# The order of work in the token-sorting block, PE's register loads and SyncE's plane loads of a fused mixture-of-experts layer

## The chip, the cores and the metric

The kernel runs on one core of a Trainium2 chip. The metric is the device time of one execution in microseconds (us). The engines are TensorE (PE, matrix products; PEld is its weight load), VectorE (DVE), ScalarE (ACT), GpSimd (POOL) and SyncE (SP), which issues most of the DMAs. Each runs its own program in order; they meet at semaphores.

## The reference

A stack of two gated layers over x (16 batches of 128 tokens of 256 channels). Each layer adds a gated attention and a gated feed-forward part. The change touches the last part alone, the mixture of experts:

```python
x2 = rmsnorm(hid, ln2_w).reshape(-1, h)
logits = x2 @ gate_w.T
probs = jax.nn.softmax(logits, axis=-1)
top_w, top_i = jax.lax.top_k(probs, TOPK)              # 4 of 16 experts
top_w = top_w / jnp.sum(top_w, axis=-1, keepdims=True)
wfull = jnp.sum(jax.nn.one_hot(top_i, E, dtype=x2.dtype) * top_w[..., None], axis=1)
gu = jnp.einsum('th,eih->tei', x2, w1)
g, u = (gu[..., :I], gu[..., I:])                      # I = 176
act = jax.nn.silu(g) * u
down = jnp.einsum('tei,ehi->teh', act, w2)
routed = jnp.einsum('te,teh->th', wfull, down)
sgu = x2 @ sh_gu_w.T
sg, su = (sgu[..., :SHI], sgu[..., SHI:])              # SHI = 352
shared = jax.nn.silu(sg) * su @ sh_down_w.T
return hid + (routed + shared).reshape(b, s, h)
...
x = x + jnp.tanh(g_ffn[1]) * _L1_ffn_ref(...)
```

## The kernel before

The mixture of experts has two stages, both written engine by engine with hand-set semaphores, so that the order of the code on an engine is the order in which it runs.

**The sorting block** (`sort_and_share`, some 1530 to 1637 us of the span) finds out which token goes to which expert, and computes the shared expert meanwhile. The 16 batches are eight pairs. The normalised rows of pairs 4 to 7 still have to be transposed: PE does it (`turn`), ACT and DVE split the result into a high and a low part (`high_x`, `rest_x`). `score(m)` computes the expert logits of pair m. DVE takes the logits out of the PSUM bank `e_l`, subtracts the maximum, ACT takes the exponential, DVE finds the four largest of each token (`chosen`) and the routing weights (`rows`, semaphore `meta_ready`). PE counts the tokens of each expert (`tally`), and DVE turns the counts into places (the count chain, from L2996). From there on each token's lane in the table of slots is located (`locate`, `find`), the table of slots is made (`identify`), and tables of where each expert ends (`mw_etab`). Between these steps lie twelve units t of the shared expert: PE `gates_and_values(t)`, ACT `gates(t)` (silu), DVE `hidden(t)`, ACT `round_hid(t)`, DVE `rest_hid(t)`, PE `down(t)`. And between these again the 16 experts' gate and up weights are made ready for the loop: SP loads them raw into three buffers (`first.load`, tile `mw_raw`, 352 KB each), ACT makes the high part (`split_hi`, L2540, in the units that `HIGH` lists), POOL or DVE the low part (`split_lo`, L2545). When a low part is done, the buffer may be loaded anew (`first.drained`). At the end POOL gathers the rows of the first slot tiles by indirect DMA (L2535).

**The loop** (`routed_experts`, some 1637 to 1867 us) goes over NT = 79 tiles of 128 slots, sorted by expert. PE turns the gathered rows (L3256), multiplies with the weights of the tile's expert (L3287 to L3289, at an address held in a register that PE loads from `mw_etab`, two tables for up to 16 tiles at a time), turns the hidden rows (L3297) and multiplies with the down weights (L3308). POOL scatters each tile's result to the tensor `slot_results`, in which each token has four places ("planes" 0 to 3, one for each of its experts), and gathers the rows of later tiles. Semaphores `sent` count the scatters.

**The end.** A plane of four batches is 512 KB; there are four groups of batches with four planes each. SP waits until `sent` says that all results of a plane are there (the numbers are in `until`), and loads this plane for all four groups (`load_plane`). DVE adds the planes of groups 0 to 2 to x, group by group and within it in the order of loading (L3380), PE sums those of the last five batches in PSUM (L3325, L3332). SP stores the four groups (L3174).

Of the kernel before, what the change touches and what calls it, by code (L numbers as in the profile page):

```python
# [2553 lines left out]
def sort_and_share(nc, stack, x_sb, ident, first, early, consts, gate, slots, filled):  # L2554
# [62 lines left out]
    n_ps = l_ps[:, 0, 0, :]  # L2617
    f_bank = l_ps[:, :, :, :].rearrange("p b a e -> p (b a e)")
# [17 lines left out]
    TALLY, LOCATE = 3, 3  # L2636
    ACT_LANES = [b for b in range(BATCHES) if b % GB != 0]
    FREE = {6: 1, 7: 2, 8: 2, 9: 3, 10: GROUPS, 11: GROUPS, 12: GROUPS, 13: GROUPS}
    HIGH = {2: (2, 3), 3: (4, 5), 4: (6,), 7: (7,), 8: (8,), 10: (9,)}
# [78 lines left out]
    def tensor(pe):  # L2718
# [9 lines left out]
        def score(m):  # L2728
            after(pe, x_lo, m - TURNS[0] + 1)
            for b in range(2 * m, 2 * m + 2):  # L2730
                tok = slice(P * (b % GB), P * (b % GB) + P)
                for k in range(KT):
                    pe.matmul(l_ps[:, b, :, :], xT[:, b // GB, 0, k, tok], gw[:, k, :, :], start=(k == 0), stop=False)  # L2733
                    mm = pe.matmul(l_ps[:, b, :, :], xT[:, b // GB, 1, k, tok], gw[:, k, :, :], start=False,
                                   stop=(k == KT - 1))
# [47 lines left out]
        for m in range(4):  # L2783
            score(m)
        turn(0)
        turn(1)
        gates_and_values(0)
        turn(2)
        turn(3)
        for m in TURNS:  # L2790
            score(m)
        for t in range(1, UNITS_S + 1):
            if t < UNITS_S:
                gates_and_values(t)
            if LOCATE < t <= LOCATE + GROUPS:
# [7 lines left out]
            if t == TALLY - 1:  # L2803
                tally()
# [4 lines left out]
    def scalar(act):  # L2809
# [65 lines left out]
    def vector(dve):  # L2875
# [75 lines left out]
        dve.scalar_tensor_tensor(var[:, :], var[:, :], 1e-6, mv[:, :, 1], ALU.add, ALU.add).then_inc(var_ready, 1)  # L2951
        dve.wait_ge(rstd_ready, 1)
        for b in range(GB):
# [3 lines left out]
        rest_x(0)  # L2957
        rest_x(1)
        hidden(0)
        rest_x(2)  # L2960
        rest_x(3)
        rest_hid(0)

        dve.wait_ge(l_psum, 1)
        chained(dve.tensor_copy(logits[:, :, :], l_ps[:, :, 0, :]))
        chained(dve.tensor_tensor(logits[:, :, :], logits[:, :, :], l_ps[:, :, 1, :], ALU.add))
        chained(dve.tensor_reduce(mx[:, :], logits[:, :, :], AX.X, ALU.max))
        dve.tensor_tensor(sh[:, :, :], logits[:, :, :], mx[:, :].unsqueeze(2).broadcast_to([P, BATCHES, EXPERTS]),
                          ALU.subtract).then_inc(shifted, 1)
        dve.wait_ge(exp_ready, 1)  # L2970
        dve.wait_ge(consts_set, 4)
        for b in range(BATCHES):
            ins = dve.max(top[:, b, :], e[:, b, 0:EXPERTS])
        chained(ins)

        chained(dve.tensor_reduce(den[:, :], top[:, :, 0:TOPK], AX.X, ALU.add))
        chained(dve.memset(top[:, :, TOPK:8], -1.0))
        for b in range(BATCHES):

            ins = dve.match_replace(rep[:, b, :], top[:, b, :], e[:, b, :], -2.0)  # L2980
        chained(ins)
        dve.tensor_scalar(chosen[:, :, :], rep[:, :, 0:EXPERTS], -1.5, None, ALU.is_lt).then_inc(chosen_ready, 1)
        hidden(1)
# [8 lines left out]
        hidden(2)  # L2992
        rest_hid(1)
# [57 lines left out]
        for t in range(2, UNITS_S):  # L3051
            rounds = LOCATE <= t < LOCATE + GROUPS
            if t > 2:
                hidden(t)
# [3 lines left out]
            if t > 2:  # L3058
                rest_hid(t - 1)
# [41 lines left out]
def routed_experts(nc, stack, x_sb, ident, first, big, sort, before, slots, results, out):  # L3101
# [63 lines left out]
    def sync(sp):  # L3165
# [92 lines left out]

    def turn_ahead(pe):
        pe.wait_ge(sort.ids_ready, 1)  # L3260
# [4 lines left out]
    def tensor(pe):  # L3265
        def gates_and_values(t):
            if t == 0:
                pe.wait_ge(sort.table_own, sort.tables_made)
# [3 lines left out]
            if t % BATCH_LOAD == 0:  # L3272
                n = min(BATCH_LOAD, NT - t)
                for row, table, top in ((0, at_gu, 2 * W_COLS), (1, at_d, D_COLS)):
                    _, got = nc.values_load_multi_w_load_instructions(
                        first.etab[0:1, row, t:t + n], engines=(mybir.EngineType.PE,), min_val=0,
                        max_val=top * (EXPERTS - 1),
                        skip_runtime_bounds_check_because="a count of at most fifteen ends times the block width")
                    for k in range(n):
                        table[t + k] = got[k]  # L3280
# [297 lines left out]
```

## Time and profile before

| | |
|---|---|
| median of 3 runs | 1879.87 us (1875.16 to 1882.75) |
| the profiled execution | 1886.2 us |
| its span (first to last instruction) | 1884.4 us |
| mean granted PE clock in it | 0.946 |
| busy share of PE, DVE, ACT, POOL | 92%, 61%, 52%, 28% |
| sorting block, loop, end | about 1530 to 1637, 1637 to 1867, 1867 to 1884 us |

The shares are means over the whole span, in which the two stages of the change are the last 350 us. Times in the views below count from the span's start. In a row of a time-ordered view the bracket says how long the engine stood idle ahead of the instruction and what ended it.

### The profile page before, as it was taken

What the parts mean: (1) busy time and instruction counts of PE and PEld (TensorE: products, weight loads), DVE (VectorE), ACT (ScalarE), POOL (GpSimd) and SP (SyncE); (2) the same over time, 40 slices, a digit from 0 to 9 for tenths busy, and PEclk for the clock granted to TensorE, in tenths of its full rate; (3) what the DMA queues carried; (4) which work ended last, traced back from release to release, by engine and by line L of the source; (5) the groups of instructions that cost most, each with busy time, mean ns of one, the idle gap of its engine ahead of it and who ended that gap; (6) DMA issues with size and microseconds to landing.
All of it is one profiled execution on the core that took longest, in us unless ns stands there. A gap on an engine that the chain in (4) does not pass through costs nothing. (4 is left out here: it accounts for less than half of the span.)

```text
span 1884.4 us, 34334 instructions
## 1 busy us (share of the span) xinstructions
PE 1732.6 (92%) x11713; PEld 1457.5 (77%) x11722; DVE 1149.5 (61%) x2605; ACT 981.1 (52%) x2535; POOL 518.6 (28%) x570
## 2 busy tenths in 40 slices
PE   7999996897699999999999999999999987698887
PEld 6666663656588888888888888888888886587775
DVE  6688883897656656556566655555555658433334
ACT  2588874695345545445456444444454447244442
POOL 4133322243311111111122111111112112556663
PEclk7799996998899999999999999999999988799898
DMA  4111122202100100100000021001000033423346
GB/s 150 58 36 36 36 81 61 89 1 93 49 13 1 46 12 13 46 1 28 29 12 23 12 61 34 13 13 34 1 13 1 1 91 117 122 78 109 98 133 219
DMA packets 48915, 97.39 MB, mean 52 GB/s; under 512 B 7466, under 2 KB 29146, under 8 KB 47764
## 3 DMA queue, kind: packets, MB, share of 16 engines
q1 hardware_dynamic: 40023, 72.44, 12.7%
q0 software_dynamic: 7584, 21.37, 3.8%
q8 instruction: 103, 1.69, 0.4%
q10 hardware_dynamic: 1144, 1.40, 0.2%
q14 instruction: 61, 0.50, 0.1%
HBM read 73.85 MB, written 20.97 MB: 50 GB/s over the span
## 5 line engine op out<-in xcount | busy, mean ns | idle before, releaser
L2050 POOL TENSOR_TENSOR hold_wq<-hold_wq,ca_rsum 128x512 f32<-128x512 f32 x128 | 133.5, 1043 | 814.7 <-DVE ca_rsum L2290 814.7
L1906 ACT ACTIVATE hold_wq<-hold_wq,ca_nb,ca_evens 128x128 f32<-128x128 f32 x256 | 123.8, 485 | 226.5 <-DVE ca_nb L2285 226.5
L1906 ACT ACTIVATE hold_wq<-hold_wq,ca_nb,c_rqs 128x128 f32<-128x128 f32 x256 | 123.8, 485 | 226.4 <-DVE ca_nb L2285 226.4
L712 DVE TENSOR_REDUCE a_mx<-a_s 128x2 f32<-128x512 f32 x256 | 164.9, 681 | 41.7 <-PE a_s L584 38.9
L503 ACT ACTIVATE a_prob<-a_s 128x512 f32<-128x512 f32 x256 | 146.9, 602 | 59.4 <-PE a_s L604 58.3
L2066 PE MATMUL ca_qk<-early_x,ca_wqkv_h 128*128 128x512 f32 x384 | 161.5, 421 | 11.3 <-DVE ca_wqkv_l L2235 11.3
L2068 PE MATMUL ca_qk<-early_x,ca_wqkv_l 128*128 128x512 f32 x384 | 152.3, 397 | 0.0
L2067 PE MATMUL ca_qk<-early_x,ca_wqkv_h 128*128 128x512 f32 x384 | 151.6, 395 | 0.0
L2187 PE MATMUL ca_acc<-ca_wo_h,ca_oT_h 128*128 128x256 f32 x512 | 145.7, 285 | 0.0
L2189 PE MATMUL ca_acc<-ca_wo_h,ca_oT_l 128*128 128x256 f32 x512 | 144.9, 283 | 0.0
L2188 PE MATMUL ca_acc<-ca_wo_l,ca_oT_h 128*128 128x256 f32 x512 | 144.9, 283 | 0.0
L2109 PE MATMUL ca_s<-ca_qk 128*128 128x128 f32 x1024 | 135.7, 275 | 7.5 <-issue 7.5
L2128 PE MATMUL ca_oT<-hold_wq,ca_values 128*128 128x128 f32 x1024 | 135.7, 276 | 0.0
L2109 PEld LDWEIGHTS ca_s<-ca_qk 128*128 128x128 f32 x1024 | 125.7, 192 | 9.3 <-issue 9.1
L2290 DVE RECIPROCAL ca_rsum<-ca_sums 128x4 f32<-128x4 f32 x128 | 22.8, 178 | 168.9 <-ACT hold_wq L1906 168.9
L2128 PEld LDWEIGHTS ca_oT<-hold_wq,ca_values 128*128 128x128 f32 x1024 | 124.9, 192 | 0.0
L2280 DVE TENSOR_TENSOR hold_wq<-ca_s,hold_wk 128x512 f32<-128x512 f32 x128 | 88.1, 688 | 53.7 <-PE ca_s L2109 53.0
L604 PE MATMUL a_s<-a_qs,a_ks 32*128 32x256 f32 x512 | 99.7, 350 | 10.1 <-ACT a_prob L503 9.0
L3308 PE MATMUL e_acc<-mw_down,t_hTs 88*128 x316 | 88.2, 404 | 18.4 <-ACT t_hTs L3236 9.4
L2297 DVE SCALAR_TENSOR_TENSOR ca_oT_l<-ca_oT,ca_bv,ca_oT_h 128x512 fp32r<-128x512 f32 x64 | 48.1, 751 | 92.6 <-ACT ca_oT_h L1920 92.6
L2187 PEld LDWEIGHTS ca_acc<-ca_wo_h,ca_oT_h 128*128 128x128 f32 x512 | 97.9, 191 | 5.5 <-DVE ca_oT_l L2299 0.2
L2188 PEld LDWEIGHTS ca_acc<-ca_wo_l,ca_oT_h 128*128 128x128 f32 x512 | 97.7, 191 | 4.9
(491 smaller groups left out, 4907.8 us busy)
## 6 DMA issues: line engine op xcount, KB each, us to landing
early_big<-slot_results SPq DMA_DIRECT2D x16, 512.0 KB, 5.3
mw_raw<-in_d_expert_w SPq DMA_DIRECT2D x12, 352.0 KB, 4.8
a_heads<-a_osb SPq DMA_DIRECT2D x124, 32.0 KB
a_wraw<-a_heads SPq DMA_DIRECT2D x31, 128.0 KB, 2.1
mw_down<-in_d_expert_d SPq DMA_DIRECT2D x1, 2816.0 KB
token_rows<-early_rows SPq DMA_DIRECT2D x1, 2176.0 KB
hold_wk<-in_c_wkT SPq DMA_DIRECT2D x1, 2064.0 KB
hold_wq<-in_c_wqT SPq DMA_DIRECT2D x1, 2064.0 KB
```

What stands on the lines that cost most here:

```text
L503: act.activation(prob[:, w % PR, :, :], s2_bank(w)[:, :, :], ACT.Exp, scale=1.0 / A_ROOT)\
L712: dve.tensor_reduce(mx[:, b % 2, :, h], s1_bank(b, u)[:, :, :], AX.X, ALU.max)\
L1906: ins = act.activation(prob[:, p, b, :], prob[:, p, b, :], ACT.Exp, bias=nb[:, p, b:b + 1], scale=row_scale[layer][:, r:r + 1], accum_out= ...
L2050: pool.tensor_tensor(prob[:, k % 2, :, :], prob[:, k % 2, :, :], rsum[:, k % 2, :].unsqueeze(2).broadcast_to([P, GB, TOKENS]), ALU.mult)\
L2066: pe.matmul(out, ah, bh, start=start, stop=False)
L2067: pe.matmul(out, ah, bl, start=False, stop=False)
L2068: return pe.matmul(out, al, bh, start=False, stop=stop)
L2109: mm = pe.matmul(s_ps[:, b, :], qk[:, p, 0, tok], qk[:, p, 1, tok], start=True, stop=True)
L2128: mm = pe.matmul(oT_ps[:, b, :], v[:, g_ % 2, b, c], pT[:, p, b, :], start=True, stop=True)
L2187: pe.matmul(acc[:, b, :], ah, bh, start=(h == 0 and b % 2 == 0), stop=False, skip_group_check=True)
L2188: pe.matmul(acc[:, b, :], ah, bl, start=False, stop=False, skip_group_check=True)
L2189: mm = pe.matmul(acc[:, b, :], al, bh, start=False, stop=(h == 3), skip_group_check=True)
```

## The change

Six things are moved; no arithmetic is added or left out.

1. PE opens the block with `turn(0)` and `turn(1)`, then scores pairs 0 and 1, turns 2 and 3, scores the rest, and computes the gates of unit 0 last. The scores of the last four batches go to another bank (`e_c`).
2. DVE chooses in two parts (`weigh` and `choose`, twelve batches, then four). `hidden(0)` and `hidden(1)` lie behind the choice, `hidden(2)` and `rest_hid(1)` behind the count chain. `tally` stands ahead of `down(0)` and waits for both parts.
3. ACT rounds all four turned pairs first and takes up the gates of unit 0 behind the exponentials; experts 3 to 6 are split in other units (`HIGH`).
4. SP issues the loads of experts 3 and 4 ahead of the wait for the routing weights and of the store of the token rows.
5. PE's two register table loads for the first 16 tiles (`load_ends(0)`) stand at the beginning of `turn_ahead`, ahead of the first transposes of gathered rows; they stood in `gates_and_values(0)` of the loop, behind the wait for the last weights.
6. SP waits for the landing of each plane load before it issues the next, except in the last round.

```diff
@@ sort_and_share, SP
         sp.dma_start(first.down[:, :], first.w2).then_inc(first.ld_d, 16)
+        for n in range(RAW_BUFS, RAW_BUFS + 2):
+            first.drained(sp, n - RAW_BUFS)
+            first.load(sp, n)
         sp.wait_ge(meta_ready, 1)
...
-        for n in range(RAW_BUFS, LATE):
+        for n in range(RAW_BUFS + 2, LATE):
@@ PE
-            if m == PAIRS - 1:
+            if GB * LAST in (2 * m + 2, 2 * m + 2 - GB):
                 mm.then_inc(l_psum, 1)
...
-            pe.wait_ge(chosen_ready, 1)
+            pe.wait_ge(chosen_ready, len(BATCHES_OF))
...
-        for m in range(4):
-            score(m)
         turn(0)
         turn(1)
-        gates_and_values(0)
+        score(0)
+        score(1)
         turn(2)
         turn(3)
-        for m in TURNS:
+        for m in range(2, PAIRS):
             score(m)
+        gates_and_values(0)
         for t in range(1, UNITS_S + 1):
             if t < UNITS_S:
                 gates_and_values(t)
+            if t == 1:
+                tally()
...
-            if t == TALLY - 1:
-                tally()
@@ ACT
-    HIGH = {2: (2, 3), 3: (4, 5), 4: (6,), 7: (7,), 8: (8,), 10: (9,)}
+    HIGH = {2: (2, 3), 3: (4,), 4: (5, 6), 7: (7,), 8: (8,), 10: (9,)}
...
-        high_x(0)
-        high_x(1)
-        gates(0)
-        high_x(2)
-        high_x(3)
-        round_hid(0)
+        for i in range(len(TURNS)):
+            high_x(i)
...
-        act.wait_ge(shifted, 1)
-        act.activation(e[:, :, 0:EXPERTS], sh[:, :, :], ACT.Exp).then_inc(exp_ready, 1)
+        for n, (a, z) in enumerate(BATCHES_OF):
+            act.wait_ge(shifted, n + 1)
+            act.activation(e[:, a:z, 0:EXPERTS], sh[:, a:z, :], ACT.Exp).then_inc(exp_ready, 1)
         act.wait_ge(ld_t, 16)
         act.activation(first.tg[:, :], g[:, :], ACT.Tanh).then_inc(tanh_ready, 1)
+        gates(0)
         for t in range(1, UNITS_S):
             gates(t)
-            if t >= 2:
-                round_hid(t - 1)
+            round_hid(t - 1)
@@ DVE
+        weigh(0)
         dve.wait_ge(consts_set, 4)
...
+        choose(0)
+        weigh(1)
+        choose(1)
+        hidden(0)
...
-        hidden(2)
-        rest_hid(1)
+        hidden(1)
+        rest_hid(0)
         dve.wait_ge(n_psum, 1)
@@ routed_experts, SP
             for n in range(GROUPS):
-                load_plane(sp, n, PLANES - 1 - j)
+                k = PLANES - 1 - j
+                load_plane(sp, n, k)
+                if j < PLANES - 1:
+                    sp.wait_ge(planes_in[PLANES * n + k], 16)
@@ PE
+    def load_ends(t):
+        n = min(BATCH_LOAD, NT - t)
+        for row, table, top in ((0, at_gu, 2 * W_COLS), (1, at_d, D_COLS)):
+            _, got = nc.values_load_multi_w_load_instructions(
+                first.etab[0:1, row, t:t + n], engines=(mybir.EngineType.PE,), min_val=0,
+                max_val=top * (EXPERTS - 1),
...
     def turn_ahead(pe):
+        pe.wait_ge(sort.table_own, sort.tables_made)
+        load_ends(0)
         pe.wait_ge(sort.ids_ready, 1)
```

On SP, from the start of the sorting block on, the order was the following (`mw_raw` and `mw_loose` are raw expert weights, `mw_down` all down weights, `token_rows` the stored rows):

```order
L2657 DMA e_cons<-in_d_consts 128x192
L2658 DMA e_steps<-in_d_consts 128x624
L2659 DMA e_g<-in_g_ffn 128x1
L2505 DMA mw_raw<-in_d_expert_w 128x704 x3
L2662 DMA mw_down<-in_d_expert_d 88x8192
L2665 DMA token_rows<-early_rows 128x4x1088
L2505 DMA mw_raw<-in_d_expert_w 128x704 x8
L2505 DMA mw_loose<-in_d_expert_w 128x704 x4
L2505 DMA mw_raw<-in_d_expert_w 128x704
```

In the changed kernel, at the same place of SP:

```order
L2660 DMA e_cons<-in_d_consts 128x192
L2661 DMA e_steps<-in_d_consts 128x624
L2662 DMA e_g<-in_g_ffn 128x1
L2505 DMA mw_raw<-in_d_expert_w 128x704 x3
L2665 DMA mw_down<-in_d_expert_d 88x8192
L2505 DMA mw_raw<-in_d_expert_w 128x704 x2
L2671 DMA token_rows<-early_rows 128x4x1088
L2505 DMA mw_raw<-in_d_expert_w 128x704 x6
L2505 DMA mw_loose<-in_d_expert_w 128x704 x4
L2505 DMA mw_raw<-in_d_expert_w 128x704
```

Two of the eight loads that stood behind the store of the token rows now stand ahead of it.

On DVE, where the logits are taken out and the four experts of each token chosen, the order was this (`e_top` holds the largest values, `early_silu` and `hid_l` are of the shared expert):

```order
L2965 COPY e_logits<-e_l 128x256
L2966 TENSOR_TENSOR e_logits<-e_logits,e_l 128x256
L2967 TENSOR_REDUCE e_mx<-e_logits 128x16
L2968 TENSOR_TENSOR e_sh<-e_logits,e_mx 128x256
L2973 MAX e_top<-e_e 128x8 x16
L2976 TENSOR_REDUCE e_den<-e_top 128x16
L2977 MEMSET e_top 128x16x4
L2980 MATCH_REPLACE e_rep<-e_top,e_e 128x20 x16
L2982 TENSOR_SCALAR e_chosen<-e_rep 128x256
L2895 TENSOR_TENSOR early_silu<-early_silu,e_u 118x512
L2984 RECIPROCAL e_rden<-e_den 128x16
```

In the changed kernel DVE has there, from the second instruction of the first part's choice to the end of the second part's:

```order
L2982 TENSOR_REDUCE e_den<-e_top 128x12
L2983 MEMSET e_top 128x12x4
L2986 MATCH_REPLACE e_rep<-e_top,e_e 128x20 x12
L2988 TENSOR_SCALAR e_chosen<-e_rep 128x192
L2969 COPY e_logits<-e_c 128x64
L2970 TENSOR_TENSOR e_logits<-e_logits,e_c 128x64
L2971 TENSOR_REDUCE e_mx<-e_logits 128x4
L2972 TENSOR_TENSOR e_sh<-e_logits,e_mx 128x64
L2979 MAX e_top<-e_e 128x8 x4
L2982 TENSOR_REDUCE e_den<-e_top 128x4
L2983 MEMSET e_top 128x4x4
L2986 MATCH_REPLACE e_rep<-e_top,e_e 128x20 x4
```

The one pass over 16 batches has become one over 12 and one over 4, the second on another bank.

On SP, where the planes are loaded, the order was this, with the semaphores that SP waits for in brackets (`t_sent2` and `t_sent3` are two of the counts of scattered results; the other two have other names):

```order
L3161 DMA early_big<-slot_results 128x1024 [waits t_sent2,t_sent3,b_bb_r,a_vT_blank]
L3161 DMA early_big<-slot_results 128x1024 x3
L3161 DMA early_big<-slot_results 128x1024 [waits t_sent2,t_sent3,b_bb_r,a_vT_blank]
L3161 DMA early_big<-slot_results 128x1024 x3
L3161 DMA early_big<-slot_results 128x1024 [waits t_sent2,t_sent3,b_bb_r,a_vT_blank]
L3161 DMA early_big<-slot_results 128x1024 x3
L3161 DMA early_big<-slot_results 128x1024 [waits t_sent2,t_sent3,b_bb_r,a_vT_blank]
L3161 DMA early_big<-slot_results 128x1024 x3
```

In the changed kernel, in the second half of the planes (the first half is like it):

```order
L3171 DMA early_big<-slot_results 128x1024 [waits t_sent2,b_bb_r,t_sent3,a_vT_blank,t_planes_in3_2]
L3171 DMA early_big<-slot_results 128x1024 [waits t_planes_in0_1]
L3171 DMA early_big<-slot_results 128x1024 [waits t_planes_in1_1]
L3171 DMA early_big<-slot_results 128x1024 [waits t_planes_in2_1]
L3171 DMA early_big<-slot_results 128x1024 [waits t_sent2,b_bb_r,t_sent3,a_vT_blank,t_planes_in3_1]
L3171 DMA early_big<-slot_results 128x1024 x3
```

Each load now has a wait on the one before; only the last three have none.

## Rows read from the trace of the kernel before

**Rows 1.** ACT in time order: start, us, line, op, out<-in, [idle <-releaser]

```profile
1565.47 0.79 ACT L2540 ACTIVATE early_big<-mw_raw 128x704 fp32r<-128x704 f32 x1 [8.92 <-DMA mw_raw<-in_d_expert_w]
1566.16 0.58 ACT L2819 ACTIVATE early_silu<-e_g 118x512 f32<-118x512 f32 x1
```

**Rows 2.** DVE in order of time, same columns, 1547 to 1568

```profile
1547.00 0.43 DVE L2965 COPY e_logits<-e_l 128x256 f32<-128x256 f32 x1 [1.40 <-PE e_l L2734]
...
1557.07 1.82 DVE L2900 TENSOR_TENSOR hid_l<-early_silu,hid_h 118x512 fp32r<-118x512 f32 x1
...
1558.81 0.16 DVE L2996 TENSOR_SCALAR e_count<-e_l 128x16 f32<-128x16 f32 x1
...
1563.98 0.20 DVE L3017 TENSOR_SCALAR e_back<-e_lane_of 128x64 f32<-128x64 f32 x1
...
1566.83 0.69 DVE L2895 TENSOR_TENSOR early_silu<-early_silu,e_u 118x512 f32<-118x512 f32 x1 [2.66 <-ACT early_silu L2819]
```

**Rows 3.** Busy us by stretch: length, PE, PEld, DVE, ACT, POOL; clock, DMA, GB/s

```profile
1620.00:1637.00 17.00, 2.94 (x13) 2.63 (x12) 8.12 (x17) 5.63 (x10) 7.97 (x8) 0.57 0.36 96
1637.00:1822.00 185.00, 162.19 (x900) 143.78 (x901) 61.44 (x265) 76.56 (x255) 113.12 (x114) 0.93 0.30 92
```

**Rows 4.** PE in order of time, end of the sorting block and first tiles

```profile
1622.54 0.58 PE L2711 MATMUL e_acc<-early_d_h,hid_h 116*128 116x256 f32 x1 [2.52 <-issue]
...
1637.03 0.66 PE L3287 MATMUL e_u<-early_big,t_xh 128*128 x1 [11.56 <-issue]
...
1648.05 1.13 PE L3308 MATMUL e_acc<-mw_down,t_hTs 88*128 x4 [2.00 <-ACT t_hTs L3236]
```

**Rows 5.** Waits of PE, 1820 to 1868: us in total, times, longest

```profile
PE e_l L3256 <- DMA mw_raw<-token_rows,mw_ids: 7.3, 3, 4.9
```

**Rows 6.** SP's issues of planes, all sixteen and the last four

```profile
1822.93 36.17 SPq L3161 DMA_DIRECT2D early_big<-slot_results  x16
...
1856.50 2.60 SPq L3161 DMA_DIRECT2D early_big<-slot_results  x4
```

**Rows 7.** DVE in order of time, behind the loop's last tile

```profile
1862.31 14.77 DVE L3380 TENSOR_TENSOR x_sb<-x_sb,early_big 128x1024 f32<-128x1024 f32 x12
```

**Rows 8.** Score matmuls (L2733 alone) by stretch: length, PE, PEld, clock, DMA, GB/s

```profile
1530.10:1537.20 7.10, 5.92 (x16) 5.28 (x16) 0.50 0.75 224
1543.20:1546.80 3.60, 3.56 (x16) 3.07 (x16) 1.00 0.65 146
```

**Rows 9.** POOL in order of time: weight splits and a loop gather

```profile
1545.91 3.34 POOL L2545 TENSOR_TENSOR early_big<-mw_raw,early_big 128x704 fp32r<-128x704 f32 x2 [11.44 <-ACT early_big L2540]
...
1556.63 1.71 POOL L2545 TENSOR_TENSOR early_big<-mw_raw,early_big 128x704 fp32r<-128x704 f32 x1 [7.39 <-ACT early_big L2540]
...
1644.59 0.94 POOL L2535 DMA_INDIRECT mw_loose<-token_rows,mw_ids  x1 [0.30 <-issue]
```

**Rows 10.** SP in order of time, sorting block

```profile
1556.59 0.39 SPq L2665 DMA_DIRECT2D token_rows<-early_rows  x1
1557.02 3.11 SPq L2505 DMA_DIRECT2D mw_raw<-in_d_expert_w  x3
```

**Rows 11.** PE's table loads, 1600 to 1650: ns min/median/max, first/last start

```profile
L3275 PEldq TENSOR_LOAD <-mw_etab x2: 1128/1213/1298, 1634.4 to 1635.7; - x2
```

**Rows 12.** ACT in order of time, last of block and first tiles

```profile
1628.25 0.38 ACT L3219 ACTIVATE t_xh<-e_l 128x256 fp32r<-128x256 f32 x1 [6.50 <-remote]
...
1647.33 0.32 ACT L3225 ACTIVATE t_silu<-e_u 128x176 f32<-128x176 f32 x1 [3.93 <-PE e_g L3289]
```

**Rows 13.** SP in order of time around 1130: a lone 512 KB load

```profile
1129.95 0.35 SPq L1830 DMA_DIRECT2D cw_raw_vo<-in_d_wo  x1
```

**Rows 14.** DMA rate in 40 slices of 1129.9 to 1133.9

```profile
GB/s 0 0 164 0 0 0 0 0 0 0 82 82 123 164 82 123 246 287 164 164 205 164 246 369 369 369 369 328 164 369 205 164 205 164 0 41 0 0 0 0
```

**Rows 15.** Stores of the result (L3174), from issue to landing

```profile
DMA to landing us min/median/max: 2.9/3.0/3.4
```

**Rows 16.** Plane loads (L3161), from issue to landing

```profile
DMA to landing us min/median/max: 4.5/5.3/6.1
```

More of the change, by code:

```diff
@@ L2617, in sort_and_share @@
     n_ps = l_ps[:, 0, 0, :]
+    late_ps = c_ps[:, :, :].rearrange("p (b a) e -> p b a e", a=2)
+    score_ps = (l_ps, late_ps)
     f_bank = l_ps[:, :, :, :].rearrange("p b a e -> p (b a e)")
@@ L2634, in sort_and_share @@
     table_own, marks_ready = s.sem("table_own"), s.sem("marks_ready")
-    TALLY, LOCATE = 3, 3
+    LOCATE = 3
+    BATCHES_OF = ((0, GB * LAST), (GB * LAST, BATCHES))
     ACT_LANES = [b for b in range(BATCHES) if b % GB != 0]
     FREE = {6: 1, 7: 2, 8: 2, 9: 3, 10: GROUPS, 11: GROUPS, 12: GROUPS, 13: GROUPS}
-    HIGH = {2: (2, 3), 3: (4, 5), 4: (6,), 7: (7,), 8: (8,), 10: (9,)}
+    HIGH = {2: (2, 3), 3: (4,), 4: (5, 6), 7: (7,), 8: (8,), 10: (9,)}
     TABLES = {8: (0,), 9: (1, 2), 10: (3,)}
@@ L2729, in score @@
             after(pe, x_lo, m - TURNS[0] + 1)
+            ps = score_ps[2 * m // (GB * LAST)]
             for b in range(2 * m, 2 * m + 2):
@@ L2732, in score @@
                 for k in range(KT):
-                    pe.matmul(l_ps[:, b, :, :], xT[:, b // GB, 0, k, tok], gw[:, k, :, :], start=(k == 0), stop=False)
-                    mm = pe.matmul(l_ps[:, b, :, :], xT[:, b // GB, 1, k, tok], gw[:, k, :, :], start=False,
+                    pe.matmul(ps[:, b, :, :], xT[:, b // GB, 0, k, tok], gw[:, k, :, :], start=(k == 0), stop=False)
+                    mm = pe.matmul(ps[:, b, :, :], xT[:, b // GB, 1, k, tok], gw[:, k, :, :], start=False,
                                    stop=(k == KT - 1))
-            if m == PAIRS - 1:
+            if GB * LAST in (2 * m + 2, 2 * m + 2 - GB):
                 mm.then_inc(l_psum, 1)
@@ L2951, in vector @@
         dve.scalar_tensor_tensor(var[:, :], var[:, :], 1e-6, mv[:, :, 1], ALU.add, ALU.add).then_inc(var_ready, 1)
+        rest_x(0)
+        rest_x(1)
         dve.wait_ge(rstd_ready, 1)
@@ L2956, in vector @@
                                      ALU.mult, ALU.mult).then_inc(xn_ready, 1)
-        rest_x(0)
-        rest_x(1)
-        hidden(0)
         rest_x(2)
         rest_x(3)
[L2962 to L2969, printed above, removed]
@@ L2970, in vector @@
-        dve.wait_ge(exp_ready, 1)
-        dve.wait_ge(consts_set, 4)
[L2972 to L2982, printed above, removed]
@@ L2983, in vector, with weigh @@
-        hidden(1)
+        def weigh(n):
+            a, z = BATCHES_OF[n]
+            dve.wait_ge(l_psum, n + 1)
+            chained(dve.tensor_copy(logits[:, a:z, :], score_ps[n][:, a:z, 0, :]))
+            chained(dve.tensor_tensor(logits[:, a:z, :], logits[:, a:z, :], score_ps[n][:, a:z, 1, :], ALU.add))
+            chained(dve.tensor_reduce(mx[:, a:z], logits[:, a:z, :], AX.X, ALU.max))
+            dve.tensor_tensor(sh[:, a:z, :], logits[:, a:z, :], mx[:, a:z].unsqueeze(2).broadcast_to([P, z - a, EXPERTS]),
+                              ALU.subtract).then_inc(shifted, 1)
@@ new lines, in choose @@
+        def choose(n):
+            a, z = BATCHES_OF[n]
+            dve.wait_ge(exp_ready, n + 1)
+            for b in range(a, z):
+                ins = dve.max(top[:, b, :], e[:, b, 0:EXPERTS])
+            chained(ins)
+            chained(dve.tensor_reduce(den[:, a:z], top[:, a:z, 0:TOPK], AX.X, ALU.add))
+            chained(dve.memset(top[:, a:z, TOPK:8], -1.0))
+            for b in range(a, z):
+                ins = dve.match_replace(rep[:, b, :], top[:, b, :], e[:, b, :], -2.0)
+            chained(ins)
+            dve.tensor_scalar(chosen[:, a:z, :], rep[:, a:z, 0:EXPERTS], -1.5, None, ALU.is_lt).then_inc(chosen_ready, 1)
@@ L3052, in vector @@
             rounds = LOCATE <= t < LOCATE + GROUPS
-            if t > 2:
-                hidden(t)
+            hidden(t)
             if rounds:
@@ L3057, in vector @@
                 locate(GB * (t - LOCATE) + 1)
-            if t > 2:
-                rest_hid(t - 1)
+            rest_hid(t - 1)
             if rounds:
@@ L3257, in turn_x @@
         mm.then_inc(xT_psum, 1)
+    def load_ends(t):
[4 more added lines that the diff above has]
+                max_val=top * (EXPERTS - 1),
+                skip_runtime_bounds_check_because="a count of at most fifteen ends times the block width")
+            for k in range(n):
+                table[t + k] = got[k]
     def turn_ahead(pe):
+        pe.wait_ge(sort.table_own, sort.tables_made)
+        load_ends(0)
         pe.wait_ge(sort.ids_ready, 1)
@@ L3267, in gates_and_values @@
             if t == 0:
-                pe.wait_ge(sort.table_own, sort.tables_made)
                 pe.wait_ge(sort.hid_lo, sort.units)
@@ L3271, in gates_and_values @@
                 pe.wait_ge(first.w_last, EXPERTS - LOWERED)
[L3272 to L3280, printed above, removed]
+            if t and t % BATCH_LOAD == 0:
+                load_ends(t)
             pe.wait_ge(x_lo, t + 1)
```

## The prediction

> **What bounds the kernel now.** Three views were read in this order: busy time by stage, the waits at each stage's end, and the queue of SyncE (SP) beside them. The change touches the last 350 us alone, so the rest of the span is taken as fixed. The reader is to see three places there that are not bound by TensorE's (PE) arithmetic. First, inside the sorting block ScalarE (ACT) stands 8.92 us for the raw weights of expert 3 and calls the next gates only at 1566.16 [rows 1], while VectorE (DVE), which feeds it, has nothing to do for 2.66 us before 1566.83 [rows 2]. Second, between block and loop PE is busy 2.94 of 17 us [rows 3], and its first loop matmul comes after 11.56 us of waiting that no semaphore explains [rows 4]. Third, at the loop's end PE waits 7.3 us in three pieces for gathered rows [rows 5]; these are the moments at which SP has four 512 KB planes on the way at once. In the loop's middle PE is the limit (162.19 of 185 us [rows 3]). The end of the span hangs on planes: SP issues the first four at 1822.93 and the last four at 1856.50, 33.6 us later [rows 6], and DVE adds twelve planes without a gap from 1862.31 to 1877.08 (14.77 us, 1.23 each) [rows 7]; from there to the span's end, 1884.4, are 7.3 us of last stores.
>
> **Scores and choice in two parts.** No arithmetic goes, it is reordered. Scoring eight batches takes a stretch of 7.1 us at a granted clock of 0.50 (one of its two lines is busy for 5.92 of it) and 3.6 us (3.56) at 1.00 [rows 8]. All sixteen are scored at 1546.8 before, since the gates of unit 0 lie between the halves. Now they follow turns and scores; I take the lower clock throughout, because the first stretch had nothing but such small matmuls and ran at 0.50. Then twelve batches cost 12/8 x 7.1 = 10.7 us, and with some 3.4 us for the turns and their rounding (estimate) they are done at about 1544.6, all sixteen at about 1548. DVE's chain, which began at 1547.00, begins some 2.4 us sooner with twelve batches. It then has six short instructions twice (0.1 to 0.4 us each, about 1 us in all), each time with a wait for ACT's exponentials. As many pieces of the shared expert as before stand ahead of the count chain, two hidden and one rest_hid. But rest_hid ran beside a split on GpSimd (POOL), from 1556.63 to 1558.34 [rows 9], and took 1.82 us where such a piece takes 0.69 [rows 2]; this split has no work at that time now, so 1.1 us go. Of 2.4 + 1.1 - 1 I get the count chain begun at about 1556.5 instead of 1558.81 [rows 2].
>
> **Weight loads ahead of the store.** SP issued experts 3, 4 and 5 from 1557.02 on, behind the wait for the routing weights and the store of the token rows (2.1 MB) that stands right ahead of them [rows 10]. Two of them now go once POOL has split experts 0 and 1, at 1549.25 [rows 9], nearly 8 us sooner, so the 8.92 us stall on ACT goes. That is not a gain of 8.92 us: late next is DVE. Its count chain ran from 1558.81 to 1564.18 [rows 2]; from 1556.5 it ends near 1561.9, and the hidden and rest_hid pieces behind it (0.68 and about 0.7) must end before the next gates: near 1563.3 against 1566.16, 2.9 us less. Against it stand the two splits of POOL (1.71 each [rows 9]) that now fall beside the count chain: a hit costs about the 1.1 us of rest_hid above, so zero to two of them, 0 to 2.3 us. In favour stands a lighter ACT in the next units, up to 1 us. All later units, the slot search and the gathers follow in a fixed order, so what unit 3 gains goes through to the loop: **-2.4 us**, between 0 and -5.
>
> **Register loads.** PE's two table loads (1.1 and 1.3 us [rows 11]) start at 1634.4 and the first loop matmul comes at 1637.03 [rows 4]; now they stand ahead of the first transposes of gathered rows. What hides them there is PE's idle time of 2.52 us before the shared expert's last product at 1622.54 [rows 4]; without it that product would end 2.4 us later, near 1628, and ACT's next piece came at 1628.25 anyway [rows 12]. At most 2.7 us are saved. But the gathers on POOL run until 1645.5 [rows 9], and ACT gets its next piece of work only at 1647.33, after 3.93 us of waiting [rows 12]; PE idles 2.00 us and resumes at 1648.05 [rows 4]. A start 2.7 us sooner makes this idle time longer by about as much. I take **-0.3 us**, between 0 and -2.7.
>
> **Planes one after another.** Twelve of the sixteen plane loads now wait for the landing of the one before. The trace of before has no lone plane in this stretch, so the price L of one link is bounded. From below: a lone load of the same size and rows elsewhere, issued at 1129.95 [rows 13], still moves bytes 3.45 us after its issue [rows 14], in the 36th of 40 slices of 0.1 us; stores of this size land in 2.9 to 3.4 us [rows 15], and they go the other way. From above: planes four at a time land in 4.5 to 6.1 us, 5.3 in the median [rows 16]. The lone load is nearest; some tenths go to the landing being seen and to the next issue, some to the gathers beside it: L = 4.15 us. Twelve links are 49.8 us where the four groups before started within 33.6. The next late is the last group: its first plane lands 4.5 us later, and DVE then has nine adds left (the last of the first group of batches, four each of two others), 9 x 1.23 = 11.1 us, because it takes the groups in order; then about 7.0 us to the span's end. From the first issue that is 49.8 + 4.5 + 11.1 + 7.0 = 72.4 us; before it was 1884.4 - 1822.93 = 61.5. **+10.9 us.** The 7.3 us of waits on gathers at PE [rows 5] go, and PE leaves its loop sooner, but this gains nothing: the adds wait for SP's chain, which starts when results are there and then runs on its own time. Every 0.1 us in L is 1.2 us at the end.
>
> By the Trainium skill (DMA: Bandwidth & Descriptors, Anatomy of one DMA) a DMA costs a fixed 2.0 us or so, most of it the wait for the last byte's receipt, plus its bytes over 436 GB/s; it gives the fit for the GpSimd path. For a plane that would be about 3.2 us (an estimate from that page), so twelve links 38.4. The trace differs, with bytes still moving 3.45 us after the issue [rows 14].
>
> **Sum.** -2.4 - 0.3 + 10.9 = +8.2 us. The profiled execution (1886.2 us, span 1884.4) lies 6.3 above the median of the runs, 1879.87, and above their highest; the terms are differences and go on the median: 1888.
>
> **Rivals.** (a) Slower: the gathers and result scatters that run beside the planes cost each link as much as planes cost each other. At L = 4.7, halfway to the 5.3 of planes in fours [rows 16], the chain is 6.6 us longer: 1894.6. It decides (more than 0.5%, 9.4 us, about what a measurement of this kernel can tell from no change) from L = 4.25 on, close to my value. Against it: the other three planes, which took most of the room in fours, are gone. (b) A plane alone lands in 3.2 us, as stores nearly do [rows 15]: twelve links 38.4, from first issue to end 61.0, less 0.5 than before, and with the 2.7 of block and register loads 1876.7. The sign turns at L = 3.47; against it the bytes [rows 14]. By the skill's rule just told this is what would happen. (c) Faster: the serial loads hide behind the loop, and PE gains its 7.3 us [rows 5] as well: 1879.87 - 2.7 - 7.3 = 1870. That needs the twelve links within the 33.6 us that the results take anyway [rows 6], L below 2.8, under the shortest landing of any 512 KB row here. (d) The block gives nothing, POOL's splits hitting the count chain twice: 1890.5. (e) The block gives 5 and the register loads their whole 2.7 us: 1883.
>
> **How the numbers follow.** Likeliest is the forecast with L from 3.9 to 4.4 and a block gain near 2.4: 1885 to 1891, 0.55; about a third of it lies above 1889.3, 9.4 us over the median. (a) has 0.18, all slower; (d) 0.08, two thirds slower; (e) 0.08 and (b) 0.06, both within the bound; (c) 0.05, faster. So slower 0.18 + 0.18 + 0.05 = 0.41, faster 0.05 with a little of (b) and (e) together, 0.07, the rest, 0.52, the same. Range: from L = 3.5 with the forecast's block, 1880, to L = 4.8 with a block that gives 1 us, 1897.
>
> **What would show it.** Right: SP's planes in twelve separate issues about 4.1 us apart from some 1820 on, the last four near 1870; DVE idle some 10 us between its third add and the fourth, then nine adds on end; PE's waits on gathers near the end gone; ACT's 8.9 us wait gone and the gates of unit 3 at 1563 to 1565; the table loads ahead of 1630, the idle time near 1648 longer. Wrong: issues under 3.5 us apart, or the last four planes issued by a wait on results rather than on landings; gates of unit 3 not sooner than 1566, or more than 5 us sooner; the loop begun 5 us sooner and still that much ahead at 1700.

## The result and the profile after

The changed kernel takes 1887.61 us in the median of 14 runs (1882.82 to 1894.30), the kernel before 1879.74 in 14 runs beside them. The ratio is 1.0047, with a 95% interval of 1.0034 to 1.0059: slower by some 9 us, forecast were 8.2. The two profiled executions hardly show this loss: their spans are 1885.0 and 1884.4 us. One reason stands in SP's first load of the sorting block, ahead of everything that was changed. In the changed kernel (time order, same columns as ahead of the prediction):

```profile
1527.28 0.34 SPq L2660 DMA_DIRECT2D e_cons<-in_d_consts  x1
```

In the kernel before:

```profile
1530.44 0.34 SPq L2657 DMA_DIRECT2D e_cons<-in_d_consts  x1
```

The block began 3.2 us sooner by chance. In the 14 profiles of this study, all alike up to there, it began between 1524.78 and 1531.67. So all times of a stage are taken below from the stage's own first event, and sums against the medians. The pair then adds up: the block began 3.2 us sooner, the way from there to the first plane issue is 3.7 us shorter (288.8 us for 292.5), and the end is 7.4 us longer (68.9 for 61.5, below).

SP's plane loads in the changed kernel, all sixteen, the last ten and the last four, answer to [rows 6]:

```profile
1816.06 49.50 SPq L3171 DMA_DIRECT2D early_big<-slot_results  x16
...
1841.21 24.35 SPq L3171 DMA_DIRECT2D early_big<-slot_results  x10
...
1863.60 1.97 SPq L3171 DMA_DIRECT2D early_big<-slot_results  x4
```

Twelve links take 47.54 us, 3.96 each: the first six 4.19, the last six 3.73. POOL's last gather and last scatter in the loop lie here:

```profile
1841.36 0.98 POOL L2535 DMA_INDIRECT mw_raw<-token_rows,mw_ids  x1 [0.31 <-issue]
...
1858.32 0.97 POOL L3224 DMA_INDIRECT slot_results<-t_ysb,mw_dest  x1 [0.30 <-issue]
```

So the first six links ran beside gathers and scatters, and most of the last six beside scatters alone. Before, the last four planes started 33.6 us after the first. From issue to landing (min, median, max), first the twelve chained planes, then the last four, which go together:

```profile
DMA to landing us min/median/max: 3.4/3.5/3.6
...
DMA to landing us min/median/max: 3.4/5.6/7.2
```

The trace has the landing of only some planes: two of the twelve and all of the last four. [rows 16] likewise stand for two of the sixteen planes, both of the last four (4.5 and 6.1 us). In three other traces with planes in fours (p3_loads, p4_block, r3_loads_x4) the landings on record are 3.7 to 9.8 us.

DVE behind the loop's last tile, against the dense twelve adds of [rows 7]:

```profile
1852.01 3.88 DVE L3397 TENSOR_TENSOR x_sb<-x_sb,early_big 128x1024 f32<-128x1024 f32 x3
1867.00 10.79 DVE L3397 TENSOR_TENSOR x_sb<-x_sb,early_big 128x1024 f32<-128x1024 f32 x9 [11.11 <-DMA early_big<-slot_results]
```

This is the picture that was forecast: three adds, 11.11 us of waiting for the chain, nine adds. A second row was not forecast. PE's sums of the last five batches wait for the last plane, which took 7.2 us beside the three issued with it:

```profile
1872.59 1.19 PE L3349 MATMUL e_l<-early_big,ident 128*128 128x256 f32 x2 [6.49 <-DMA early_big<-slot_results]
1873.58 1.91 PE L3349 MATMUL e_u<-early_big,ident 128*128 128x512 f32 x2
1875.29 1.92 PE L3349 MATMUL e_g<-early_big,ident 128*128 128x512 f32 x2
```

They end at 1877.2, DVE's adds at 1877.8: two paths, 0.6 us apart. From the first plane issue to the end of the span are 68.9 us, against 61.5 before and 72.4 in the forecast.

PE's waits from 1820 to 1868, against [rows 5]:

```profile
PE e_l L3269 <- DMA mw_raw<-token_rows,mw_ids: 5.3, 3, 2.9
PE e_l L3349 <- DMA early_big<-slot_results: 1.0, 1, 1.0
PE e_c L3269 <- DMA mw_raw<-token_rows,mw_ids: 0.5, 1, 0.5
```

The waits for gathered rows are 5.8 us where they were 7.3: not gone, and not shown to be less either. In other traces they are 3.4 to 8.2 us with planes in fours (r3_loads_x4, p2_no_planes) and 2.2 and 3.2 us one at a time (p1_planes, q4_adds).

In the block, DVE's count chain, against [rows 2]:

```profile
1553.99 0.17 DVE L3008 TENSOR_SCALAR e_count<-e_l 128x16 f32<-128x16 f32 x1
...
1556.86 1.32 DVE L3022 MAX8 e_first<-e_sh 128x8 f32<-128x16 f32 x16
1558.22 0.99 DVE L3024 TENSOR_SCALAR e_tile_of<-e_first 128x64 f32<-128x64 f32 x1
1559.24 1.63 DVE L3025 TENSOR_SCALAR e_tile_of<-e_tile_of 128x64 f32<-128x64 f32 x1
1560.91 0.20 DVE L3026 TENSOR_SCALAR e_tile_of<-e_tile_of 128x64 f32<-128x64 f32 x1
```

POOL beside it, against [rows 9]:

```profile
1557.46 3.36 POOL L2545 TENSOR_TENSOR early_big<-mw_raw,early_big 128x704 fp32r<-128x704 f32 x2 [17.99 <-ACT early_big L2540]
```

And ACT, against [rows 1]:

```profile
1556.59 1.46 ACT L2540 ACTIVATE early_big<-mw_raw 128x704 fp32r<-128x704 f32 x2
1562.95 0.60 ACT L2826 ACTIVATE early_silu<-e_g 118x512 f32<-118x512 f32 x1 [4.90 <-DVE hid_l L2904]
```

The wait of 8.92 us for weights is gone, and ACT waits 4.90 us for DVE in its place. The chain starts 26.71 us after the block's first load where it started after 28.37, 1.7 us sooner. Two tensor-scalars, for which 0.2 us are usual, took 0.99 and 1.63 us and ended within 0.1 us of the ends of POOL's two splits: 2.2 us. So the gates of unit 3 come 35.67 us after the block's first load where they came after 35.72.

### The profile page after: what moved, and what is told of

It is laid out like the page before. It is cut to its first block and busy times, and to the rows that moved or that the text cites. A ratio compares the mean times of both kernels' runs of the same rounds, so it can differ in the third digit from the quotient of the medians.

```text
span 1885.0 us, 34340 instructions
## 1 busy us (share of the span) xinstructions
PE 1738.4 (92%) x11713; PEld 1459.5 (77%) x11722; DVE 1147.6 (61%) x2612; ACT 975.2 (52%) x2534; POOL 516.9 (27%) x570
```

## The experiments

Twelve kernels ran, five rounds each, four on one chip beside the kernel before. The ratios are to the kernel before, with 95% intervals.

| kernel | what it is | ratio | interval |
|---|---|---|---|
| p1_planes | before, planes in a chain | 1.0048 | 1.0031 to 1.0064 |
| p2_no_planes | changed, planes as before | 0.9995 | 0.9981 to 1.0008 |
| p3_loads | before, register loads moved | 0.9990 | 0.9976 to 1.0004 |
| p4_block | before, new order of the block | 0.9992 | 0.9978 to 1.0007 |
| q1_pairs | changed, planes two at a time | 0.9974 | 0.9958 to 0.9991 |
| q2_one_round | changed, chain in the first round | 0.9979 | 0.9962 to 0.9995 |
| q3_two_rounds | changed, chain in two rounds | 1.0011 | 0.9993 to 1.0028 |
| q4_adds | changed, adds in landing order | 1.0020 | 1.0002 to 1.0037 |
| r1_pairs_adds | q1 with adds in landing order | 0.9976 | 0.9959 to 0.9994 |
| r2_pairs_split | q1 with one split later | 0.9976 | 0.9959 to 0.9993 |
| r3_loads_x4 | before, register loads four times | 0.9988 | 0.9971 to 1.0005 |
| r4_pairs_alone | before, planes two at a time | 1.0003 | 0.9986 to 1.0020 |

**The parts alone.** p1_planes is the kernel before with this, and p2_no_planes the changed kernel with it undone:

```diff
-                load_plane(sp, n, PLANES - 1 - j)
+                k = PLANES - 1 - j
+                load_plane(sp, n, k)
+                if j < PLANES - 1:
+                    sp.wait_ge(planes_in[PLANES * n + k], 16)
```

> The kernel before with the chained plane loads alone. Theory (my sum, with the links as the changed kernel's trace shows them): twelve links of about 4.0 us stand where 33.6 us stood, the first of the last four planes lands in about 3.4 us, nine adds follow: from the first plane issue to the end about 69 us instead of 61.5, so +7 to +8 us, ratio about 1.004. Rival: the chain lies partly beside the loop's end anyway and the loss of the changed kernel comes from the sorting block, then this one is within 2 us of the kernel before.

> The changed kernel without the chained plane loads (planes four at a time as before). Theory: block and register loads stand alone, -3 (my forecast of 2.7) to -7 us (the first plane issue came 6.9 us sooner in the one profiled pair). Rival: the new order of the block costs time on most runs and the single pair of profiles misleads: 0 to +4 us, with p1 then well under +7.

The theory held: the chain alone costs all that the whole change costs (1.0048 and 1.0047), and without it the changed kernel is the same as the kernel before or a little faster. The -3 to -7 us expected of p2_no_planes did not come: it is -0.9 us, from -3.6 to +1.5. SP in p1_planes, all planes and the last four with the stores:

```profile
1817.68 51.92 SPq L3161 DMA_DIRECT2D early_big<-slot_results  x16
...
1867.63 1.96 SPq L3161 DMA_DIRECT2D early_big<-slot_results  x4
1872.31 10.49 SPq L3174 DMA_DIRECT2D out_x<-x_sb  x4
```

Twelve links of 4.16 us here, 71.5 us from the first issue to the end at 1889.2; in p2_no_planes these are 61.2. The forecast's own link was 4.15.

p3_loads moves the register loads alone, p4_block is p2_no_planes with them at the old place:

```diff
     def turn_ahead(pe):
+        pe.wait_ge(sort.table_own, sort.tables_made)
+        load_ends(0)
         pe.wait_ge(sort.ids_ready, 1)
...
```

> The kernel before with PE's first two register table loads moved ahead of the first transposes, and nothing else. Theory (forecast): the first loop matmul comes up to 2.7 us sooner but PE then stands idle that much longer until the gathers end, so the time changes by 0 to -1 us. Rival: the 2.7 us go through to the end: -2.7 us, ratio 0.9986.

> The kernel before with the new order of the sorting block alone (scores, choice in two parts, weight loads ahead of the store), register loads and planes as before. Theory: the gates of unit 3 come 2 to 3 us sooner and this goes through to the first plane issue: -2 to -4 us. Rival: what unit 3 gains is lost again before the loop, since the gathers of the first tiles and their end set when the loop runs: within 1 us of the kernel before.

Both medians lie 1 to 2 us below the kernel before, and neither interval excludes that nothing is gained; theory and rival of either run are not told apart. The traces say more than the times. PE in p3_loads, at the two places of [rows 4]:

```profile
1633.27 0.65 PE L3291 MATMUL e_u<-early_big,t_xh 128*128 x1 [6.33 <-DVE early_big L2545]
...
1643.73 1.13 PE L3312 MATMUL e_acc<-mw_down,t_hTs 88*128 x4 [1.29 <-issue]
```

The first loop matmul, 11.56 us of unexplained waiting before, now waits for DVE's low part of the last weights: with the register loads gone, that is late next. The idle time before the first down product did not grow by 2.7 us with the earlier start. It was 1.29 us instead of 2.00 (2.56 in the changed kernel), and ended while POOL's last gather of the row (issued at 1643.24) was still to be finished. So the forecast's reason for -0.3 us fails. The size of the gain stays open: p3_loads has -1.9 us, from -4.5 to +0.8.

In p4_block the raw weights of expert 3 landed later (ACT waited 2.88 us for them) and POOL's splits fell apart, one beside DVE's search for maxima. Its count chain:

```profile
1557.82 0.53 DVE L3024 TENSOR_SCALAR e_tile_of<-e_first 128x64 f32<-128x64 f32 x1
1558.39 0.20 DVE L3025 TENSOR_SCALAR e_tile_of<-e_tile_of 128x64 f32<-128x64 f32 x1
```

With 0.33 us of hits, the gates of unit 3 came 32.0 us after the block's first load, 3.7 sooner than before. The forecast had 2.9 without hits.

**How many rounds in a chain.** The edits are in one line:

```diff
-                if j < PLANES - 1:
+                if j < PLANES - 1 and n % 2:      # q1_pairs
+                if j < 1:                         # q2_one_round
+                if j < 2:                         # q3_two_rounds
                     sp.wait_ge(planes_in[PLANES * n + k], 16)
```

> The changed kernel, but SP waits only after every second plane load, so that planes go two at a time. Theory (the loss is the length of SP's chain): six links of some 4.5 to 5 us are 27 to 30 us, below the 33.6 us in which the results come anyway, so from the first plane issue to the end about 61 to 62 us again and the kernel is back at the 1878 us of p2_no_planes or 1 to 3 us below (fewer waits for gathers). Rival: planes two at a time land no sooner than four at a time, 5.3 us or more: the chain of 32 us and more then holds the last round: 1881 to 1885.

> The changed kernel with the wait after each plane load in the first round only. Theory: four links end 16.5 us after the first issue, some 5 us later than the second round could start, but the third round still starts when its results are there: no loss, within 2 us of p2_no_planes (1878). Rival: any serial round pushes the rest back by its excess: +5 us, 1883.

> The changed kernel with the wait in the first two rounds. Theory: eight links end 33 us after the first issue, just when the last round's results are there; the last eight planes then go nearly together and land some 8 to 10 us later: 0 to +4 us on p2_no_planes, 1878 to 1882. Rival (the loss comes with every link alike, two thirds of 9.6): 1884.5.

With no, one, two and three rounds in a chain the ratios are 0.9995, 0.9979, 1.0011 and 1.0047: steps of -3, +6 and +7 us, each with an uncertainty of some 4. The first round's links cost nothing that was measured: in the trace they end 18.4 us after the first issue, and the third round starts at 20.7, no later than before (22.6). Two rounds are about 3 us slower than p2_no_planes (0 to 4 were expected; the rival's 6.5 lies inside the uncertainty). SP in q3_two_rounds, all planes, the last eight and the last four:

```profile
1808.42 38.82 SPq L3171 DMA_DIRECT2D early_big<-slot_results  x16
...
1842.84 4.41 SPq L3171 DMA_DIRECT2D early_big<-slot_results  x8
1845.17 2.08 SPq L3171 DMA_DIRECT2D early_big<-slot_results  x4
```

Eight links end 34.4 us after the first issue, and the last four planes start at 36.7, some 3 us later than before; with three rounds they start at 47.5. From the first issue to the end the traces have 61.2, 59.1, 62.4 and 68.9 us with no, one, two and three rounds. So there the third round is most of the loss, since nothing is left to hide behind; the times alone do not tell it from the second. That is the length of SP's chain against the 33.6 us in which results come.

For q1_pairs the expected time came, but not in the expected way. Its planes, all and the last four:

```profile
1809.63 42.44 SPq L3171 DMA_DIRECT2D early_big<-slot_results  x16
...
1850.06 2.01 SPq L3171 DMA_DIRECT2D early_big<-slot_results  x4
```

The last four start 40.4 us after the first, not 33.6: a pair takes 5.2 to 8.4 us, 6.7 in the mean, longer than the 5.3 us at which the rival began. DVE waits for them:

```profile
1846.13 3.88 DVE L3397 TENSOR_TENSOR x_sb<-x_sb,early_big 128x1024 f32<-128x1024 f32 x3
1853.85 10.79 DVE L3397 TENSOR_TENSOR x_sb<-x_sb,early_big 128x1024 f32<-128x1024 f32 x9 [3.84 <-DMA early_big<-slot_results]
```

From the first issue to the end are 62.3 us, no gain on the 61.5 before. But executions differ: with pairs the traces of r4_pairs_alone, r2_pairs_split and r1_pairs_adds, below, have 62.9, 59.4 and 58.7 us.

r4_pairs_alone puts the pairs into the kernel before:

> The kernel before with planes two at a time and nothing else. Theory (pairs are hidden and spare some waits for gathers; block and register loads give some 1 to 2 us of q1_pairs' gain): 1 to 3 us faster than the kernel before, ratio 0.9985 to 0.9995. Rival: the whole of q1_pairs' 4.9 us comes from the planes: ratio 0.9974.

It is not faster at all (1.0003), as neither theory nor rival had it. So the pairs alone give nothing that was measured, block and register loads alone give at most 3.6 us (p2_no_planes, on another chip), and together they were measured at 0.9974, 0.9976 and 0.9976 in three kernels. The intervals just allow the parts to add up (0.9981 of p2_no_planes by 1.0 of the pairs); whether they help each other is open.

**What is late next.** q4_adds turns DVE's two loops round, and the store's waits with them:

```diff
-        for n in range(GROUPS - 1):
-            for j in range(PLANES):
+        for j in range(PLANES):
+            for n in range(GROUPS - 1):
...
-                sp.wait_ge(added, PLANES * (n + 1))
+                sp.wait_ge(added, (GROUPS - 1) * (PLANES - 1) + n + 1)
```

> The changed kernel with DVE's twelve adds in the order in which the planes land (round by round), so that only three are left behind the last round. Theory as forecast (nine adds behind the chain are on the path): the six adds that go ahead give 6 x 1.2 = 7.2 us. Rival, from the changed kernel's trace: PE's sums of the last five batches wait for the last plane until 1872.6 and end 0.6 us before DVE, so only about 0.5 us are gained.

Neither end was met: 1.0020 against 1.0047 is some 5 us, with an uncertainty of 4. The trace shows why it is not 7.2. DVE in q4_adds:

```profile
1846.64 11.06 DVE L3397 TENSOR_TENSOR x_sb<-x_sb,early_big 128x1024 f32<-128x1024 f32 x9
1861.36 2.56 DVE L3397 TENSOR_TENSOR x_sb<-x_sb,early_big 128x1024 f32<-128x1024 f32 x2 [3.66 <-DMA early_big<-slot_results]
1864.24 0.96 DVE L3397 TENSOR_TENSOR x_sb<-x_sb,early_big 128x768 f32<-128x768 f32 x1 [0.32 <-DMA early_big<-slot_results]
```

And PE's last sums:

```profile
1865.59 1.19 PE L3349 MATMUL e_l<-early_big,ident 128*128 128x256 f32 x2 [5.35 <-DMA early_big<-slot_results]
...
1868.29 1.91 PE L3349 MATMUL e_g<-early_big,ident 128*128 128x512 f32 x2
```

DVE is through at 1865.2, PE's sums at 1870.2. The nine adds were on the path, and as soon as they are off it the sums of the last plane are late. From the first issue to the end are 64.8 us against 68.9; 1.5 of the difference are quicker links (46.0 against 47.5 us), some 2.7 the adds.

r1_pairs_adds does the same to q1_pairs:

> Planes two at a time (q1_pairs) and DVE's adds in the order of landing. Theory (in q1_pairs DVE is the last, with nine adds behind a wait of 3.84 us, and PE's sums end some 2 us ahead of it): the end now waits for PE's sums, so about 2 us less than q1_pairs, ratio to the kernel before about 0.9965. Rival: the adds were hidden behind the loop's end anyway: ratio as q1_pairs, 0.9974.

0.9976 is what q1_pairs has. Its DVE:

```profile
1854.32 14.79 DVE L3397 TENSOR_TENSOR x_sb<-x_sb,early_big 128x1024 f32<-128x1024 f32 x12
```

The twelve adds ran without a gap. In the old order the fourth of them, due at 1858.2, would have needed a plane issued at 1857.5, so in this execution the new order spared a wait. But the wait is not there in every execution: DVE stood 3.84 us in q1_pairs and 4.01 in r4_pairs_alone, and not at all in r2_pairs_split, whose order is the old one. In the times nothing is left of it.

**The hits of POOL on DVE.** r2_pairs_split is q1_pairs with one number moved:

```diff
-    HIGH = {2: (2, 3), 3: (4,), 4: (5, 6), 7: (7,), 8: (8,), 10: (9,)}
+    HIGH = {2: (2,), 3: (3, 4), 4: (5, 6), 7: (7,), 8: (8,), 10: (9,)}
```

> Planes two at a time, and ACT makes the high part of expert 3 one unit later, so that POOL's two splits no longer run back to back beside DVE's count chain. Theory (a tensor-scalar beside a split takes 1.0 and 1.6 us where it takes 0.2 alone): the hits in the count chain shrink from 2.2 us to 0.3, and the gates of unit 3 come 33 us after the block's first load is issued (as in p4_block and q4_adds) where they come 34.6 to 35.7 with the hits; the time falls by up to 2 us on q1_pairs. Rival: the chain is not what unit 3 waits for: gates of unit 3 as before, time as q1_pairs.

Its count chain:

```profile
1560.70 1.01 DVE L3024 TENSOR_SCALAR e_tile_of<-e_first 128x64 f32<-128x64 f32 x1
1561.75 0.20 DVE L3025 TENSOR_SCALAR e_tile_of<-e_tile_of 128x64 f32<-128x64 f32 x1
```

One hit is left (0.8 us), the second is gone, and the gates of unit 3 come 33.4 us after the block's first load (34.6 in q1_pairs). The place in the trace is as expected; the time (0.9976) shows no gain that could be measured.

**A run that says nothing on its question.**

> The kernel before with PE's first two register table loads done four times over at their old place, three times 2.4 us more (7.2) ahead of the loop. Theory of the forecast (PE then stands idle until the gathers end, so a start sooner or later moves only that idle time, 2.0 us long): of the 7.2 us some 2 are swallowed, the time rises by about 5 us, and the one pair that the change moves is worth close to nothing. Rival (the idle time does not end with the gathers, as p3_loads shows 1.29 us of it with the earlier start): all of it goes through, +7 us, and the one pair is worth its 2.4 us.

```diff
             if t % BATCH_LOAD == 0:
-                n = min(BATCH_LOAD, NT - t)
-                ...
+                for again in range(4 if t == 0 else 1):
+                    load_ends(t)
```

PE's table loads in this stretch of r3_loads_x4:

```profile
L3262 PEldq TENSOR_LOAD <-mw_etab x2: 1133/1216/1300, 1632.9 to 1634.3; - x2
```

The trace has two loads, not eight: the repeated ones, whose values nothing used, did not run. The run is one more of the kernel before, and its 0.9988 (0.9971 to 1.0005) shows what such a comparison is worth: differences of 0.1% are not told apart.

## Why the prediction was right, and where it was not

The size and the sign came from the step that they were put to. **Planes one after another**: +10.9 us forecast, 1.0047 against 0.9995 measured, some 10 us with an uncertainty of 3.5. Its terms in the changed kernel's trace: twelve links 47.5 us (forecast 49.8; 49.95 in p1_planes), the last round's first plane 3.4 (4.5), nine adds 10.8 (11.1), the rest 7.2 (7.0). They make 68.9 us, 7.4 more than before instead of 10.9; in p1_planes the end grew by 10.0. The link was 3.96, 4.16 and 3.83 us in three profiles (the changed kernel, p1_planes, q4_adds) for 4.15. It came from the lone load's rows [rows 13, 14] and not from planes in fours, whose 5.3 us are the mean of two landings; rival (b) with 3.2 us is too short, since the shortest landing of a plane was 3.4. The fit of the Trainium skill (DMA: Bandwidth & Descriptors, Anatomy of one DMA), which would give the same 3.2 us, is for another path, and the measurement decides. Rival (a) with 4.7 is too long: the links beside POOL's gathers took 4.19 us in the changed kernel and 4.48 in p1_planes, the later ones 3.73 and 3.84. Rival (c), the chain hidden, is the one that q2_one_round makes true for one round.

That the sum, +8.2, meets the measured 8 to 9 us so closely is in part luck: neither of its two parts, planes and block with register loads, is measured to better than some 3 us.

Three steps were wrong, and none of them carried much of the sum.

First, "The 7.3 us of waits on gathers at PE [rows 5] go": 5.8 us were left with one plane at a time. The forecast took the four planes as their only cause, from one trace. It did not matter, as the forecast said, since DVE's adds waited for SP.

Second, the register loads: "a start 2.7 us sooner makes this idle time longer by about as much". In p3_loads it was shorter, in the changed kernel 0.6 us longer. What ends it was read from one coincidence with the end of the gathers, and that does not repeat; what does end it stays open. So does the value: p3_loads (-4.5 to +0.8 us) leaves the forecast's whole range from 0 to -2.7.

Third, what is late behind the chain. The forecast had DVE alone; PE's sums of the last plane run 0.6 us ahead of it, and q4_adds met them.

**Block**: the terms were right in kind and one was mis-sized. The count chain came 1.7 us sooner (forecast 2.3), the granted clock was 0.50 (1.2 GHz) through all scores as assumed, the weights' wait went and DVE was next. POOL's hits, with a range of 0 to 2.3 us, were put in the middle and came at the upper end, 2.2 us. So unit 3 gained nothing in the changed kernel's trace, where the forecast had -2.4 for the block with a lighter ACT; counted from the block's start, its sign of being wrong, gates not sooner than 1566, is there. p4_block, with 0.3 us of hits, had the gain (3.7 us). Yet something is gained on the way to the first plane issue: it lies 288.8 us behind the block's first load in the changed kernel's trace and 282.2 to 287.4 in the eight others with the new block, against 288.5 to 292.5 in the four with the old block and the old register loads. Where it comes from, one execution of each kernel does not show. In time, block and loads together are -0.9 us (-3.6 to +1.5) for a forecast of -2.7, which the interval holds.

## What to carry to other kernels

A chain of transfers costs its number of links times the full time from issue to landing, and is free only as long as it is shorter than what it hides behind: price it by the landing of one lone transfer of the same shape, and put it beside the time in which the data come about. One round in a chain cost nothing that was measured, three cost some 10 us. When a wait is taken from an engine, look at what runs beside the engine that is late next, and whether the two hold each other up; and when two profiles are compared, count from the first event of the stage, since the stage itself began up to 7 us earlier or later.

## What the runs showed of the hardware

A tensor-scalar of DVE with one operand in SBUF, 0.20 us alone, took 1.63 us beside POOL's split and ended 0.05 us after it (1560.87 against 1560.82). The Trainium skill (SBUF — State Buffer, SBUF: two separate sides) says that GpSimd shares one port pair with those instructions of DVE that run in a two-port mode or (against a GpSimd instruction that reads SBUF) have two inputs in SBUF, and that whichever starts first locks it for a whole instruction, so that the other waits for its end. The trace agrees as to the wait, with 0.99 and 1.63 us for two tensor-scalars, each of which ends with a split; their mode no run here shows. Not every instruction of DVE waits: the sixteen searches for maxima of L3022, which ran on beside the same split (from 1557.46), took 1.32 us, as they did in the kernel before with no split beside them.

The more planes went together, the later the last of them landed. Planes alone landed in 3.4 to 4.6 us (eight of them on record, in the changed kernel, p1_planes and q4_adds). A pair took 5.2 to 8.4 us in q1_pairs from its first issue to the next pair's, 6.7 in the mean, against 7.9 for two links one after another in the changed kernel. Planes in fours landed in 3.7 to 9.8 us in four traces.
